# A state-space and attention sandwich: the skip term D·xh moves from TensorE to GpSimd, the decay of the inter-chunk term to ScalarE, and two smaller steps move beside them

## The chip, the cores and the metric

The kernel runs on one core of a Trainium2 chip. The metric is the device time of one execution in microseconds. TensorE is called PE, VectorE DVE, ScalarE ACT, GpSimd POOL and SyncE, which issues most DMAs here, SP, as in the profile.

## The reference, cut to what matters

The input is 8 sequences of 1024 tokens with 256 features. First comes a state-space layer (8 heads of 64, state of 128), then an attention over the 8 sequences at each position with a routed expert layer behind it.

```python
    def step(h, inp):
        dA_t, dtx_t, B_t, C_t = inp
        h = h * dA_t[:, :, None, None] + dtx_t[..., None] * B_t[:, :, None, :]
        y_t = jnp.einsum('bhpn,bhn->bhp', h, C_t)
        return (h, y_t)
    ...
    y = jnp.swapaxes(ys, 0, 1) + D[None, None, :, None] * xh
    y = y.reshape(batch, L, D_INNER) * jax.nn.silu(z)
    return residual + jnp.einsum('bli,di->bld', y, out_proj_w)
...
    attn = jax.nn.softmax(scores, axis=-1)
    ctx = jnp.einsum('bhts,sbhd->tbhd', attn, v).reshape(T, B, C)
```

The kernel does the scan in chunks of 128 tokens. In a chunk, y is the sum of three terms: what the state carried in from earlier chunks gives, scaled by a decay for each token and head (the inter term), what the tokens of the chunk give one another (the intra term), and the skip term D·xh.

## The kernel before, in words

The work is cut into 32 units: chunk by chunk, two of the eight sequences at a time. Each unit goes through seven stages, and a software pipeline runs them with fixed lags in units, [0, 1, 2, 3, 7, 8, 9] for A1, A2, A3, B1, B2, B3, B4: A1 is the input norm, projection and convolution, A2 the chunked scan, A3 the output projection and residual norm, B1 the norm, query, key and value projection of the attention layer, B2 scores, softmax and weighted values, B3 the output projection, B4 the router's logits. One iteration of the pipeline handles a different unit in each stage. Every engine has its own program, in which the steps of the seven stages stand in an order written out by hand; engines meet through semaphores. Nothing is reordered at run time: what stands behind a waiting instruction on its engine waits too. Iterations in which all stages run are a hardware loop, those at either end are written out. After the main loop come a drain, the routing, and the expert layer over sorted tiles.

The steps that matter here, in one iteration and for each of the two sequences r:

- PE multiplies the state into a bank (line 523: pW for r=0, pV for r=1; the inter term), then computes the intra term into pZ (`intra`, lines 525 to 531): for each of four blocks of 128 columns one product of xhT with a diagonal matrix of D (line 527, the skip term) and on top two products of em and dtx (line 529). Each fp32 product is two passes, and shows as two instructions.
- DVE scales the inter term by the decay and writes y (`between`, line 1146), adds the intra term (`within`, line 1153), and later adds the new state (`carry`, line 1159). Around these stand, on DVE, the attention steps: `scores` (lines 1103, 1110, 1185, 1187), `total` (1210, 1212), `context` (1117), the bias add of the projection (`biased`, 1166), the four taps of the convolution (1175).
- POOL multiplies xh by dt (dtx, 1639) and by another decay (wdtx, 1645), divides the attention weights by their sum (1658), spreads them over the values (425, `weighted`, twice an iteration), and multiplies y by silu(z) (1685).
- ACT computes the exponentials em (809), the copies out of PSUM, dt with two table loads (991, 992) and the values' copy (822, `values`).
- At the start of an iteration PE transposes the context cx that DVE's two `context` steps of the iteration before have made (line 491, pY<-ident,cx); in program order it stands ahead of nearly all of PE's other work of that iteration.

The order on DVE late in an iteration is: mask(1), between(0), within(0), taps 1 and 2, carry(0), between(1), within(1), biased(0), carry(1), context(1), biased(1).

Of the kernel before, what the change touches and what calls it, by code (L numbers as in the profile page):

```python
# [75 lines left out]
class Pass:  # L76
# [28 lines left out]
    def tick(self, per, n=0):  # L105

        return self._hold(("tick", per, n), lambda u: u * per + n, per * (max(self.schedule.lags) + self.schedule.units))
# [10 lines left out]
MAIN = Schedule([0, 1, 2, 3, 7, 8, 9], UNITS)  # L118
A1, A2, A3, B1, B2, B3, B4 = MAIN.lags
# [14 lines left out]
def program(nc, a):  # L134
    with ExitStack() as ctx:
# [51 lines left out]
        skip_of, skip = sb("skip_of", [P, XB]), sb("skip", [P, XB, P])  # L187
# [133 lines left out]
        alog_e, skip_ok = sem("alog_e"), sem("skip_ok")  # L321
# [115 lines left out]
        def _(sp):  # L437
# [16 lines left out]
            def body(p):  # L454
                if p.runs(A1) and p.first > A1:
                    sp.wait_ge(xn_ok, p.prev(A1))
                    sp.dma_start(xa[:], x_unit(x_v, p.unit(A1))).then_inc(xa_in, 16)
                if p.runs(A3):
                    sp.wait_ge(x1_ok, p.prev(A3))
                    sp.dma_start(xr[:], x_unit(x_v, p.unit(A3))).then_inc(xr_in, 16)  # L460
                if p.first == B3:
                    sp.wait_ge(eb_ok, 5)
                if p.runs(B3):
                    sp.wait_ge(x0b_ok, p.prev(B3))
                    sp.wait_ge(x1_out, p.prev(B3, 16, 16))
                    sp.dma_start(x1r[:], x_unit(x1_v, p.unit(B3))).then_inc(x1r_in, 16)
                if p.runs(A3):
                    sp.wait_ge(x1_ok, p.now(A3))
                    sp.dma_start(x_unit(x1_v, p.unit(A3)), x1[:]).then_inc(x1_out, 16)
                if p.runs(B4):  # L470
                    sp.wait_ge(hb_ok, p.now(B4))
                    sp.dma_start(x_unit(h_v, p.unit(B4)), h[:]).then_inc(h_out, 16)
# [13 lines left out]
        def _(pe):  # L486
# [19 lines left out]
            pe.wait_ge(skip_ok, 2)  # L506
# [18 lines left out]
            def intra(r, out):  # L525
                for b in range(XB):
                    nc.tensor.matmul(out[:, b * P:(b + 1) * P], xhT[:, b, r, :], skip[:, b, :], start=True, stop=False, skip_group_check=True)  # L527
                    for hd in (2 * b, 2 * b + 1):
                        mm = nc.tensor.matmul(out[:, hd * HD:(hd + 1) * HD], em[:, r, hd, :],  # L529
                                              dtx[:, r, hd * HD:(hd + 1) * HD], start=False, stop=True, skip_group_check=True)  # L530
                return mm
# [267 lines left out]
        def _(act):  # L799
# [16 lines left out]

            def values(p, r, bank):

                act.wait_ge(qkv_ps, p.prev(B1, 2, r + 1))
                for t in range(2):  # L820
                    act.wait_ge(pv_ok[t], p.prev(B2))
                copy(vals[:, ring_of(p.unit(B1)), :, row_of(p.unit(B1), r)].rearrange("p o c s -> p (o c s)"), bank).then_inc(v_sb, 1)  # L822
# [66 lines left out]
            def body(p):  # L889
# [89 lines left out]
                if p.runs(A2):  # L979
                    decays(p, 1).then_inc(exp_ok, 1)  # L980
                if p.runs(A1):
# [11 lines left out]
                if p.runs(B1):  # L993
                    values(p, 0, pY[:, 1, 0:DM])
                if p.runs(B3):
# [54 lines left out]
        def _(dve):  # L1050
# [29 lines left out]
            v.tensor_copy(skip_of[0:HD, :], d_skip[0:HD, 0:NH:2])  # L1080
            v.tensor_copy(skip_of[HD:P, :], d_skip[HD:P, 1:NH:2]).then_inc(skip_ok, 1)
# [4 lines left out]
            dve.wait_ge(skip_ok, 1)  # L1086
            for b in range(XB):
                ins = v.tensor_scalar(skip[:, b, :], ident[:], skip_of[:, b:b + 1], None, ALU.mult)
            ins.then_inc(skip_ok, 1)
# [50 lines left out]
            def between(p, r, bank):  # L1140

                dve.wait_ge(inter_ps, p.prev(A2, 2, r + 1))
                dve.wait_ge(ex_ok, p.now(A2))
                dve.wait_ge(yT_ps, p.now(A3))
                yr = y[:, r, :].rearrange("p (h d) -> p h d", h=NH)
                v.tensor_tensor(yr, bank.rearrange("p (h d) -> p h d", h=NH), ex[:, 1, r, :].unsqueeze(2).to_broadcast([P, NH, HD]),
                                ALU.mult).then_inc(yin_ok, 1)
# [97 lines left out]
            def body(p):  # L1245
# [16 lines left out]
                if p.runs(A1):  # L1262
                    dve.wait_ge(xa_in, p.prev(A1, 16, 16))
                    dve.wait_ge(xn_ok, p.prev(A1))
                    norm_stats(ln_a, lambda n: p.prev(A1, 2, n), xa, st_a, mv_a)
# [13 lines left out]
                if p.runs(B2):  # L1279
                    total(p)  # L1280
                if p.runs(A2):
                    mask(p, 0)
                if p.runs(B3):
                    second_sum(p)
                if p.runs(A1):
# [198 lines left out]
        def _(pool):  # L1484
# [113 lines left out]
            def body(p):  # L1598
# [48 lines left out]

                def decayed(r):
# [134 lines left out]
```

## Time and profile before

| | |
|---|---|
| median of 3 runs | 1721.51 us (1721.41 to 1723.97) |
| the profiled execution | 1722.12 us, span of its instructions 1720.4 us |
| busy share of the span | PE 89%, DVE 76%, POOL 69%, ACT 54% |
| granted TensorE clock, mean | 0.961 |
| DMA | 78.18 MB, mean 45 GB/s |

The span holds the start and the filling of the pipeline (to about 320 us), the iterations in which all stages run (to about 1200 us), the drain (to about 1385 us), and routing and experts. A share over the whole span mixes these, so the rows below are from single stretches. In rows of a timeline the columns are start in us, duration in us, engine, line, operation, output<-inputs, shape and how many instructions are merged; in square brackets stands the idle time ahead of it and what ended it.

### The profile page before, as it was taken

What the parts mean: (1) busy time and instruction counts of PE and PEld (TensorE: products, weight loads), DVE (VectorE), ACT (ScalarE), POOL (GpSimd) and SP (SyncE); (2) the same over time, 40 slices, a digit from 0 to 9 for tenths busy, and PEclk for the clock granted to TensorE, in tenths of its full rate; (3) what the DMA queues carried; (4) which work ended last, traced back from release to release, by engine and by line L of the source; (5) the groups of instructions that cost most, each with busy time, mean ns of one, the idle gap of its engine ahead of it and who ended that gap; (6) DMA issues with size and microseconds to landing.
All of it is one profiled execution on the core that took longest, in us unless ns stands there. A gap on an engine that the chain in (4) does not pass through costs nothing.

```text
span 1720.4 us, 29915 instructions
## 1 busy us (share of the span) xinstructions
PE 1537.5 (89%) x8190; PEld 1164.0 (68%) x8190; DVE 1308.7 (76%) x2609; ACT 929.1 (54%) x1668; POOL 1178.5 (69%) x1366
## 2 busy tenths in 40 slices
PE   2999999999999999999999999999799934888881
PEld 2677667777777777777777777777579933666661
DVE  2455459888888888888888888888867745577775
ACT  2565566666566666665666666665421202455553
POOL 3344448878777778887777788878765616477764
PEclk9899999999999999999999999999899965999996
DMA  3001000010110000111101001110000022234421
GB/s 112 13 19 38 18 18 25 26 32 31 53 38 30 30 30 30 30 32 56 34 30 30 30 30 30 36 55 25 25 31 24 25 110 68 71 109 126 123 96 42
DMA packets 55739, 78.18 MB, mean 45 GB/s; under 512 B 6477, under 2 KB 48128, under 8 KB 55296
## 3 DMA queue, kind: packets, MB, share of 16 engines
q1 hardware_dynamic: 46496, 50.17, 9.1%
q0 software_dynamic: 9184, 27.28, 5.1%
q8 instruction: 30, 0.49, 0.1%
q14 instruction: 29, 0.24, 0.0%
HBM read 52.00 MB, written 26.35 MB: 46 GB/s over the span
## 4 chain that ended last, share of the span: by engine, by line
PE 83%; DVE 5%; issue 4%; ACT 4%; POOL 2%; DMA 1%; SPq 0%; ACTq 0%; DVEq 0%; POOLq 0%
PE pZ L500 7%; PE pX L679 7%; PE pX L500 7%; PE pY L500 6%; PE pZ L529 5%; PE pY L547 5%; PE pW L500 5%; PE pX L764 4%; PE pY L764 4%; PE pZ L527 4%; PE pZ L588 3%; PE pW L690 3%; PE pZ L534 3%; PE pY L491 2%; PE pY L515 2%
## 5 line engine op out<-in xcount | busy, mean ns | idle before, releaser
L425 POOL TENSOR_TENSOR spread<-qkv,pr 128x2048 f32<-128x2048 f32 x52 | 235.3, 4525 | 9.8 <-POOL pr L1658 9.3
L1175 DVE SCALAR_TENSOR_TENSOR pX<-xs,conv_w,pX 128x256 f32<-128x256 f32 x384 | 162.4, 484 | 43.1 <-ACT pX L969 41.9
L1103 DVE TENSOR_TENSOR spread<-qkv 128x2048 f32 (+1 forms) x64 | 152.4, 2382 | 11.4 <-issue 11.4
L1117 DVE TENSOR_REDUCE cx<-spread 128x256 f32<-128x2048 f32 x52 | 118.6, 2281 | 42.7 <-POOL spread L425 42.7
L1110 DVE TENSOR_REDUCE sc<-spread 128x128 f32<-128x2048 f32 x64 | 146.4, 2288 | 2.2
L529 PE MATMUL pZ<-dtx,em 128*128 128x64 f32 x1024 | 142.5, 262 | 0.0
L1639 POOL TENSOR_TENSOR dtx<-xh,dt 128x512 f32<-128x512 f32 x64 | 78.0, 1239 | 90.7 <-ACT xh L928 90.7
L529 PEld LDWEIGHTS pZ<-dtx,em 128*128 128x128 f32 x1024 | 134.9, 192 | 0.0
L679 PE MATMUL pX<-xnT,w_in 128*128 128x256 f32 x512 | 120.6, 390 | 2.0 <-ACT xnT L944 2.0
L500 PE MATMUL pY<-w_qkv,xbT 128*128 128x256 f32 (+1 forms) x376 | 120.5, 457 | 1.4 <-ACT xbT L887 1.4
L500 PE MATMUL pZ<-w_out,yT 128*128 128x256 f32 x512 | 117.9, 384 | 1.1 <-ACT yT L846 1.1
L500 PE MATMUL pX<-w_in,xnT 128*128 128x512 f32 x256 | 117.6, 603 | 0.0
L1652 POOL TENSOR_TENSOR state<-state,ex 128x512 f32 (+1 forms) x64 | 66.9, 1045 | 68.4 <-PE pW L523 44.7
L822 ACT COPY qkv<-pY 128x256 f32 (+1 forms) x62 | 39.0, 629 | 133.0 <-PE pY L500 133.0
L527 PE MATMUL pZ<-skip,xhT 128*128 128x128 f32 x512 | 109.2, 295 | 0.3 <-DVE y L1153 0.3
L679 PEld LDWEIGHTS pX<-xnT,w_in 128*128 128x128 f32 x512 | 97.6, 196 | 16.1 <-ACT xnT L944 3.1
L500 PEld LDWEIGHTS pZ<-w_out,yT 128*128 128x128 f32 x512 | 96.2, 193 | 13.7 <-ACT yT L846 1.5
L527 PEld LDWEIGHTS pZ<-skip,xhT 128*128 128x128 f32 x512 | 82.5, 191 | 31.2 <-issue 30.1
L500 PEld LDWEIGHTS pY<-w_qkv,xbT 128*128 128x128 f32 x376 | 69.0, 190 | 50.0 <-issue 45.0
L547 PE MATMUL pY<-ident,state 128*128 128x128 f32 x384 | 93.4, 413 | 0.0
L547 PEld LDWEIGHTS pY<-ident,state 128*128 128x128 f32 x384 | 92.4, 336 | 0.0
L1123 DVE TENSOR_TENSOR em<-em,pV 128x1024 f32<-128x1024 f32 x64 | 76.1, 1190 | 20.2 <-ACT em L809 20.2
(339 smaller groups left out, 4161.8 us busy)
## 6 DMA issues: line engine op xcount, KB each, us to landing
xa<-in_x SPq DMA_DIRECT2D x32, 256.0 KB, 2.8
xr<-in_x SPq DMA_DIRECT2D x32, 256.0 KB, 3.2
rows_d<-x SPq DMA_DIRECT2D x32, 256.0 KB, 2.2
x1r<-rows_d SPq DMA_DIRECT2D x32, 256.0 KB, 3.1
rows_d<-h SPq DMA_DIRECT2D x32, 256.0 KB, 2.2
qkv<-in_w SPq DMA_DIRECT2D x2, 2048.0 KB, 9.9
w_in<-in_w_in SPq DMA_DIRECT2D x1, 1288.0 KB, 5.5
out<-y,idx POOLq DMA_INDIRECT x71, 2.5
```

The source lines that it names most:

```text
L425: engine.tensor_tensor(into[:, r, :, :].rearrange("p (h d) s -> p h d s", d=AD), vals[:, ring_of(p.unit(B2)), :, :].rearrange("p o (h d) s ...
L500: mm = nc.tensor.matmul(out, lhs(k), weights[:, k, start_col:start_col + cols], start=(k == 0), stop=(k == kn - 1))
L527: nc.tensor.matmul(out[:, b * P:(b + 1) * P], xhT[:, b, r, :], skip[:, b, :], start=True, stop=False, skip_group_check=True)
L529: mm = nc.tensor.matmul(out[:, hd * HD:(hd + 1) * HD], em[:, r, hd, :], dtx[:, r, hd * HD:(hd + 1) * HD], start=False, stop=True, skip_gro ...
L547: mm = nc.tensor.matmul(out[:, c, r, :], late[:, r, c * P:(c + 1) * P, s], ident[:], start=(s == 0), stop=(s == ROWS - 1), skip_group_chec ...
L679: mm = nc.tensor.matmul(xT_v[:, b, :, :], w_in[:, k, COL_X + b * P:COL_X + (b + 1) * P], xnT[:, k, :, :], start=(k == 0), stop=(k == KC - 1))
L764: mm = nc.tensor.matmul(out, rowsT[:, c, r, :], weights[:, bass.ds(e, 1), c, :], start=False, stop=(c == KC - 1), skip_group_check=True)
L1103: v.tensor_tensor(prod[:, r, :, :], qk[:, group_of(p.unit(B2)), DM:2 * DM], qk[:, slot_of(p.unit(B2), r), 0:DM].to_broadcast([P, ROWS, DM] ...
L1110: v.tensor_reduce(sc[:, r, :, :].rearrange("p h s -> p s h"), prod[:, r, :, :].rearrange("p s (h d) -> p s h d", d=AD), AX.X, ALU.add).the ...
L1117: v.tensor_reduce(cx[:, r, :], weigh[:, r, :, :], AX.X, ALU.add).then_inc(cx_ok, 1)
L1175: ins = v.scalar_tensor_tensor(xT_v[:, b, :, :], xs[:, b, :, k:k + P], conv_w[:, b, k:k + 1], xT_v[:, b, :, :], ALU.mult, ALU.add)
L1639: ins = g.tensor_tensor(by_heads(dtx, r), by_heads(xh, r), dt[:, r, :].unsqueeze(2).to_broadcast([P, NH, HD]), ALU.mult)
```

## The change

The skip term leaves PE: the four products of line 527 fall away for each r, and each product of em and dtx now writes its 64 columns alone. In its place POOL writes y = D·xh for both r in one instruction, right behind wdtx, after PE has transposed the previous y. The inter term is no longer scaled by DVE while it is copied: ACT scales it in place in its PSUM bank (`grown`, eight instructions of 64 columns for each r, one for each head, because the scale is one column of ex), and DVE's `between` becomes a plain add of that bank to y, of the same shape as before. The division of the attention weights moves from POOL to DVE, behind the reciprocal. The input statistics (`norm_stats` on xa) move from the front of DVE's iteration to the middle of the iteration before, as a stage A0 of its own; the pipeline becomes one iteration longer. On POOL the four small steps of `shifted` for A3 move behind the first `weighted`. On SP the store of h goes first and the load of xa goes behind the load of x1r. The preparation of the diagonal D matrices at the start falls away.

```diff
-MAIN = Schedule([0, 1, 2, 3, 7, 8, 9], UNITS)
-A1, A2, A3, B1, B2, B3, B4 = MAIN.lags
+MAIN = Schedule([0, 1, 2, 3, 4, 8, 9, 10], UNITS)
+A0, A1, A2, A3, B1, B2, B3, B4 = MAIN.lags
...
             def intra(r, out):
                 for b in range(XB):
-                    nc.tensor.matmul(out[:, b * P:(b + 1) * P], xhT[:, b, r, :], skip[:, b, :], start=True, stop=False, skip_group_check=True)
                     for hd in (2 * b, 2 * b + 1):
                         mm = nc.tensor.matmul(out[:, hd * HD:(hd + 1) * HD], em[:, r, hd, :],
-                                              dtx[:, r, hd * HD:(hd + 1) * HD], start=False, stop=True, skip_group_check=True)
+                                              dtx[:, r, hd * HD:(hd + 1) * HD], start=True, stop=True)
...
+            def grown(p, r, bank):
+
+                act.wait_ge(inter_ps, p.prev(A2, 2, r + 1))
+                act.wait_ge(ex_ok, p.now(A2))
+                for hd in range(NH):
+                    ins = nc.scalar.activation(bank[:, hd * HD:(hd + 1) * HD], bank[:, hd * HD:(hd + 1) * HD], ACT.Copy, scale=ex[:, 1, r, hd:hd + 1])
+                ins.then_inc(inex_ok, 1)
...
             def between(p, r, bank):
 
-                dve.wait_ge(inter_ps, p.prev(A2, 2, r + 1))
-                dve.wait_ge(ex_ok, p.now(A2))
-                dve.wait_ge(yT_ps, p.now(A3))
-                yr = y[:, r, :].rearrange("p (h d) -> p h d", h=NH)
-                v.tensor_tensor(yr, bank.rearrange("p (h d) -> p h d", h=NH), ex[:, 1, r, :].unsqueeze(2).to_broadcast([P, NH, HD]),
-                                ALU.mult).then_inc(yin_ok, 1)
+                dve.wait_ge(inex_ok, p.prev(A2, 2, r + 1))
+                dve.wait_ge(skip_ok, p.now(A2))
+                v.tensor_tensor(y[:, r, :], bank, y[:, r, :], ALU.add).then_inc(yin_ok, 1)
...
                 if p.runs(B2):
                     total(p)
+                    dve.wait_ge(rden_ok, p.now(B2))
+                    v.tensor_tensor(pr[:], pr[:], rden[:].unsqueeze(3).to_broadcast([P, 2, AH, ROWS]), ALU.mult).then_inc(pr_ok, 1)
...
+                if p.runs(A2):
+                    pool.wait_ge(yT_ps, p.now(A3))
+                    g.tensor_tensor(y[:, :, :].rearrange("p r (h d) -> p r h d", h=NH), xh[:, :, :].rearrange("p r (h d) -> p r h d", h=NH),
+                                    d_skip[:].unsqueeze(1).unsqueeze(3).to_broadcast([P, 2, NH, HD]), ALU.mult).then_inc(skip_ok, 1)
...
-                if p.runs(A3):
-                    shifted(p, A3, ln_c, var_c, rs_c, nm_c, mv_c)
                 if p.runs(B2):
-                    pool.wait_ge(rden_ok, p.now(B2))
-                    g.tensor_tensor(pr[:], pr[:], rden[:].unsqueeze(3).to_broadcast([P, 2, AH, ROWS]), ALU.mult).then_inc(pr_ok, 1)
                     pool.wait_ge(v_sb, p.prev(B1, 2))
                     pool.wait_ge(pr_ok, p.now(B2))
                     weighted(g, p, 0)
+                if p.runs(A3):
+                    shifted(p, A3, ln_c, var_c, rs_c, nm_c, mv_c)
```

On ACT, late in the loop's iteration, from the second exponential em to the silu of xhT, this stood before:

```order
L809 ACTIVATE em<-pY 128x1024
...
L983 ACTIVATE dt_e<-dt_in 128x16
...
L814 ACTIVATE s<-s,nm_c,rs_c 128x256 x2
...
L991 ACT_TABLE_LOAD
L991 ACTIVATE dt<-dt_e 128x16
L992 ACT_TABLE_LOAD
L992 ACTIVATE table<-half 128x1
...
L822 COPY qkv<-pY 128x256
...
L814 ACTIVATE s<-s,nm_f,rs_f 128x256 x2
...
L1001 ACTIVATE xhT<-pX 128x1024
```

and this stands there now:

```order
L806 ACTIVATE em<-pY 128x1024
L819 ACTIVATE pW<-pW,ex 128x64 x8
...
L989 ACTIVATE dt_e<-dt_in 128x16
...
L811 ACTIVATE s<-s,nm_c,rs_c 128x256 x2
...
L997 ACT_TABLE_LOAD
L997 ACTIVATE dt<-dt_e 128x16
L998 ACT_TABLE_LOAD
L998 ACTIVATE table<-half 128x1
...
L827 COPY qkv<-pY 128x256
L819 ACTIVATE pV<-pV,ex 128x64 x8
...
L811 ACTIVATE s<-s,nm_f,rs_f 128x256 x2
...
L1009 ACTIVATE xhT<-pX 128x1024
```

Two groups of eight small instructions have come in, the second of them behind all of dt's steps and behind the first copy of the values.

On DVE, in the middle of the iteration, from the sum of the weights to the first context step, this stood before (em is mask(0), the second s the second sum with its statistics):

```order
L1210 TENSOR_REDUCE den<-pr 128x32
L1212 RECIPROCAL rden<-den 128x32
L1123 TENSOR_TENSOR em<-em,pV 128x1024
L1203 TENSOR_TENSOR s<-pZ,x0b 128x512
L1056 BN_STATS st_f<-s 128x6 x2
...
L1060 BN_AGGR mv_f<-st_f 128x2 x2
...
L1175 SCALAR_TENSOR_TENSOR pX<-xs,conv_w,pX 128x256 x2
...
L1292 TENSOR_TENSOR dt_in<-pZ,dt_bias 128x16
L1117 TENSOR_REDUCE cx<-spread 128x256
```

and this now:

```order
L1209 TENSOR_REDUCE den<-pr 128x32
L1211 RECIPROCAL rden<-den 128x32
L1277 TENSOR_TENSOR pr<-pr,rden 128x256
L1125 TENSOR_TENSOR em<-em,pV 128x1024
L1202 TENSOR_TENSOR s<-pZ,x0b 128x512
L1064 BN_STATS st_f<-s 128x6 x2
...
L1068 BN_AGGR mv_f<-st_f 128x2 x2
...
L1064 BN_STATS st_a<-xa 128x6 x2
...
L1068 BN_AGGR mv_ab<-st_a 128x2 x2
...
L1293 TENSOR_TENSOR dt_in<-pZ,dt_bias 128x16
L1119 TENSOR_REDUCE cx<-spread 128x256
```

The division has come in ahead of mask(0), and the statistics of xa, which stood at the front of the iteration, ahead of the taps and the first context step.

## Rows read from the trace of the kernel before

**Rows 1.** Window, us, busy us (instructions) of PE, weight loads, DVE, ACT, POOL; clock, DMA.
```profile
1068.00:1104.00 36.00, 36.00 (x200) 26.52 (x199) 31.98 (x57) 22.82 (x41) 28.05 (x36) 1.00 0.11 36
```
**Rows 2.** Timeline of PE: the transposes of cx in three iterations.
```profile
321.75 0.66 PE L491 MATMUL pY<-ident,cx 128*128 128x128 f32 x4
...
703.48 0.66 PE L491 MATMUL pY<-ident,cx 128*128 128x128 f32 x4
...
1199.73 0.66 PE L491 MATMUL pY<-ident,cx 128*128 128x128 f32 x4
```
**Rows 3.** Timeline of PE: inter term and first half of the intra term.
```profile
726.35 1.13 PE L523 MATMUL pW<-state,cb 128*128 x2
727.31 0.38 PE L527 MATMUL pZ<-skip,xhT 128*128 128x128 f32 x2
727.53 0.56 PE L529 MATMUL pZ<-dtx,em 128*128 128x64 f32 x4
727.93 0.44 PE L527 MATMUL pZ<-skip,xhT 128*128 128x128 f32 x2
...
729.94 2.80 PE L500 MATMUL pY<-w_qkv,xbT 128*128 128x512 f32 x8
```
**Rows 4.** Timeline of ACT in the same iteration.
```profile
726.46 1.02 ACT L809 ACTIVATE em<-pY 128x1024 f32<-128x1024 f32 x1 [1.04 <-PE pY L518]
727.38 0.21 ACT L983 ACTIVATE dt_e<-dt_in 128x16 f32<-128x16 f32 x1
...
731.40 0.20 ACT L992 ACTIVATE table<-half 128x1 f32<-128x1 f32 x1
733.19 0.62 ACT L822 COPY qkv<-pY 128x256 f32 x1 [1.58 <-PE pY L500]
733.60 1.08 ACT L814 ACTIVATE s<-s,nm_f,rs_f 128x256 f32<-128x256 f32 x2
```
**Rows 5.** Timeline of DVE: end of one iteration, late steps of the next.
```profile
699.55 0.68 DVE L1166 TENSOR_TENSOR qkv<-pY,qkv_b 128x512 f32 x1
...
700.75 2.28 DVE L1117 TENSOR_REDUCE cx<-spread 128x256 f32<-128x2048 f32 x1
...
729.73 0.68 DVE L1146 TENSOR_TENSOR y<-pW,ex 128x512 f32<-128x512 f32 x1
730.52 0.69 DVE L1153 TENSOR_TENSOR y<-pZ,y 128x512 f32<-128x512 f32 x1
```
**Rows 6.** Timelines of DVE and PE where PE waited for the context.
```profile
1231.67 2.28 DVE L1117 TENSOR_REDUCE cx<-spread 128x256 f32<-128x2048 f32 x1
...
1234.09 0.63 PE L491 MATMUL pY<-ident,cx 128*128 128x128 f32 x4 [1.03 <-DVE cx L1117]
```
**Rows 7.** Groups of ACT instructions: count, busy us, mean ns, idle before.
```profile
L809 ACT ACTIVATE em<-pY 128x1024 f32<-128x1024 f32 x64 | 65.0, 1016 | 33.9 <-PE pY L518 33.9
L969 ACT ACTIVATE pX<-pX,conv_b,conv_w 128x256 f32<-128x256 f32 x128 | 63.6, 534 | 2.2
...
L814 ACT ACTIVATE s<-s,nm_c,rs_c 128x256 f32<-128x256 f32 x64 | 34.6, 589 | 4.3 <-POOL nm_c L1547 4.3
...
L978 ACT COPY cb_new<-pW 128x512 f32<-128x512 f32 x32 | 18.8, 586 | 23.6 <-PE pW L690 23.6
...
L954 ACT ACTIVATE pr<-sc 128x256 f32<-128x256 f32 x26 | 10.6, 408 | 1.7 <-DVE sc L1187 1.7
```
**Rows 8.** POOL's timeline, then line 1187 on DVE (ns min/median/max).
```profile
716.24 2.23 POOL L1645 TENSOR_TENSOR wdtx<-dtx,ex 128x512 f32<-128x512 f32 x2
...
721.85 4.52 POOL L425 TENSOR_TENSOR spread<-qkv,pr 128x2048 f32<-128x2048 f32 x1 [0.42 <-POOL pr L1658]
...
L1187 DVE TENSOR_TENSOR sc<-sc,mx x32: 424/495/1108, 262.0 to 1361.8; 128x256 f32<-128x256 f32 x32
```
**Rows 9.** Timeline of PE while the pipeline fills: two waits.
```profile
73.74 1.12 PE L534 MATMUL pZ<-wdtx,cb 128*128 128x512 f32 x2 [0.25 <-DVE state L1159]
...
189.75 0.66 PE L491 MATMUL pY<-ident,xb 128*128 128x128 f32 x4 [0.92 <-ACT xb L814]
```

More of the change, by code:

```diff
@@ L105, in tick @@
     def tick(self, per, n=0):
-        return self._hold(("tick", per, n), lambda u: u * per + n, per * (max(self.schedule.lags) + self.schedule.units))
+        return self._hold(("tick", per, n), lambda u: (u - self.schedule.lags[1]) * per + n, per * (max(self.schedule.lags) + self.schedule.units))
     def prev(self, lag, per=1, n=0):
@@ L186, in program @@
         pool_held, dve_held = sb("pool_held", [P, 24]), sb("dve_held", [P, 24])
-        skip_of, skip = sb("skip_of", [P, XB]), sb("skip", [P, XB, P])
         table = sb("table", [P, 1])
@@ L320, in program @@
         consts, prep, zeroed = sem("consts"), sem("prep"), sem("zeroed")
-        alog_e, skip_ok = sem("alog_e"), sem("skip_ok")
+        alog_e, skip_ok, inex_ok = sem("alog_e"), sem("skip_ok"), sem("inex_ok")
         xa_in, xr_in, x1r_in, x1_out, h_out = (sem(n) for n in ("xa_in", "xr_in", "x1r_in", "x1_out", "h_out"))
@@ L454, in body @@
             def body(p):
-                if p.runs(A1) and p.first > A1:
-                    sp.wait_ge(xn_ok, p.prev(A1))
-                    sp.dma_start(xa[:], x_unit(x_v, p.unit(A1))).then_inc(xa_in, 16)
+                if p.runs(B4):
+                    sp.wait_ge(hb_ok, p.now(B4))
+                    sp.dma_start(x_unit(h_v, p.unit(B4)), h[:]).then_inc(h_out, 16)
                 if p.runs(A3):
@@ L466, in body @@
                     sp.dma_start(x1r[:], x_unit(x1_v, p.unit(B3))).then_inc(x1r_in, 16)
+                if p.runs(A0) and p.first > A0:
+                    sp.wait_ge(xn_ok, p.now(A1))
+                    sp.dma_start(xa[:], x_unit(x_v, p.unit(A0))).then_inc(xa_in, 16)
                 if p.runs(A3):
@@ L469, in body @@
                     sp.dma_start(x_unit(x1_v, p.unit(A3)), x1[:]).then_inc(x1_out, 16)
-                if p.runs(B4):
-                    sp.wait_ge(hb_ok, p.now(B4))
-                    sp.dma_start(x_unit(h_v, p.unit(B4)), h[:]).then_inc(h_out, 16)
             MAIN.run(sp, body)
@@ L505, in _ @@
             pe.wait_ge(prep, 1)
-            pe.wait_ge(skip_ok, 2)
             def args(p, r):
@@ L980, in body @@
                     decays(p, 1).then_inc(exp_ok, 1)
+                    grown(p, 0, pW)
                 if p.runs(A1):
@@ L994, in body @@
                     values(p, 0, pY[:, 1, 0:DM])
+                if p.runs(A2):
+                    grown(p, 1, pV)
                 if p.runs(B3):
@@ L1079, in _ @@
             dve.wait_ge(alog_e, 1)
-            v.tensor_copy(skip_of[0:HD, :], d_skip[0:HD, 0:NH:2])
-            v.tensor_copy(skip_of[HD:P, :], d_skip[HD:P, 1:NH:2]).then_inc(skip_ok, 1)
             v.tensor_scalar(neg_a[:], neg_a[:], -1.0, None, ALU.mult).then_inc(route, 1)
@@ L1085, in _ @@
             dve.wait_ge(consts, 1)
[L1086 to L1089, printed above, removed]
             for c in range(KC):
@@ L1261, in body @@
                     rest(p, 0, cum_rows)
[L1262 to L1265, printed above, removed]
                 if p.runs(A2):
@@ L1284, in body @@
                     second_sum(p)
+                if p.runs(A0):
+                    dve.wait_ge(xa_in, p.prev(A0, 16, 16))
+                    dve.wait_ge(xn_ok, p.now(A1))
+                    norm_stats(ln_a, lambda n: p.prev(A0, 2, n), xa, st_a, mv_a)
                 if p.runs(A1):
@@ L1646, in body @@
                     ins.then_inc(wdtx_ok, 1)
+                if p.runs(A2):
+                    pool.wait_ge(yT_ps, p.now(A3))
+                    g.tensor_tensor(y[:, :, :].rearrange("p r (h d) -> p r h d", h=NH), xh[:, :, :].rearrange("p r (h d) -> p r h d", h=NH),
+                                    d_skip[:].unsqueeze(1).unsqueeze(3).to_broadcast([P, 2, NH, HD]), ALU.mult).then_inc(skip_ok, 1)
                 def decayed(r):
```

## The prediction

> **What bounds the kernel now.** I read the busy time by windows first. With all stages running PE is busy for all of a 36 us window, at full clock, against 31.98 us of DVE, 28.05 of POOL and 22.82 of ACT [rows 1]. A busy PE need not be a PE at its peak, so next comes its timeline. The transposes of cx start at 321.75, 703.48 and 1199.73 [rows 2]; 38.17 us divides the first distance into ten iterations and the second into thirteen. So 23 iterations run at 38.17 us each, as regular as a sequence that waits for nobody. While the pipeline fills, PE does wait, in the first units for DVE's new state and later 0.92 us for ACT's xb [rows 9]. The other question is how near the others are behind PE. DVE's second context step ends at 700.75 + 2.28 = 703.03, and PE transposes its result at 703.48 [rows 5, 2]. A hand-over from DVE to PE takes 1234.09 - 1231.67 - 2.28 = 0.14 us where PE did wait [rows 6]. That leaves 0.31 us of slack on this edge: PE is the bound, with DVE's chain right behind it.
>
> **What the change removes.** In the first half of the intra term, block starts run from 727.31 to 729.94, 2.63 us. The four passes of em and dtx take 727.93 - 727.53 = 0.40 us of issue, so four blocks take 1.60 and the skip products the other 1.03 us [rows 3]. Twice an iteration this is 2.06 us: PE alone would run at 36.11 us. (The mean duration of a product, longer, is no price, since they overlap.)
>
> **What it adds on ACT.** Sixteen small activations an iteration, PSUM to PSUM, 64 columns, with one scale read from SBUF. No row shows one. The nearest is the convolution's, PSUM to PSUM, 256 columns, scale and bias from SBUF: 534 ns; a pair occupies 63.6/64 = 0.994 us, so neighbours overlap by 2 x 534 - 994 = 74 ns [rows 7]. An operand from SBUF costs (589 - 408)/2 = 91 ns, by the norm with two and the exponential with none, and a column (1016 - 586)/512 = 0.84 ns [rows 7]. So 534 - 91 - 192 x 0.84 = 282 ns each, p = 208 ns from one to the next. From below: the 16-column activation takes 0.21 us and the next could start after 0.11 (the pitch at the next row), so with 48 columns more d = 0.25, p = 0.15. From above: two operands, from SBUF, 589 - 161 = 428 ns, p = 0.34. I take 0.208, because the convolution differs from it in least.
>
> The Trainium skill (ScalarE: Activation LUTs, What ACT_TABLE_LOAD costs) gives 186 ns + 0.833 ns a column, about 93 ns more for each pointer operand, and 93 ns of overlap. That is an estimate of 332 ns and p = 239 ns, with which the chain below would be 37.64 us and the whole 1700. The trace agrees with its 93 ns (91 by the rows), but not with one price for both memories: 534 ns in PSUM against 589 in SBUF.
>
> **Where these lie.** ACT has room, but the second group lies on a chain. I count from the start of PE's cx transposes (703.48). PE executes no product of the intra term between them and em, so the change leaves that distance alone.
> - em starts at 22.98 (726.46), as before. The first group can start when the inter term has ended, 726.35 + 1.13 = 727.48, so at 24.04 with 0.04 to hand over, my estimate, as ACT follows PE closely at em too [rows 3, 4].
> - It takes 8p. Then dt and its two table loads, from 727.38 to 731.60, less the 0.10 by which small steps overlap: 4.12; the values' copy 0.41 [rows 4]; before, ACT waited 1.58 us there, now it does not.
> - The second group takes 7p + d; its input, the second inter term, PE finishes before ACT gets there.
> - A hand-over (0.14), then on DVE between(1) 0.79 (as 729.73 to 730.52), within(1), biased(0) and carry(1) at 0.60 each (two of them 699.55 to 700.75), context(1) 2.28, a hand-over 0.14 [rows 5, 6]. Then PE can transpose cx again.
>
> The sum is 22.98 + 1.06 + 4.12 + 0.41 + 5.15 + 15p + d = 33.72 + 15p + d. With p = 0.208 and d = 0.282 it is 37.12 us. This is above PE's 36.11, so it becomes the bound: PE waits 1.0 us an iteration at cx, and **half of the gain goes to a new wait behind ACT.** The iteration gains 1.05 us.
>
> **What is covered.** DVE gets the division, at about the 424 ns of line 1187 with the same shape and two SBUF inputs [rows 8]; the statistics of xa (about 1 us) only move, into the time in which DVE waits for POOL. DVE's own work, 31.98 of 36 us or 33.9 an iteration, becomes 34.3, below 37.12. Line 1187 also takes up to 1108 ns [rows 8], beside POOL's work; the division stands beside POOL's new multiply and may lose as much, or more. By busy time DVE has 37.1 - 34.3 = 2.8 us to spare; part of that are gaps, so I take half, 1.4 us, as what it may be late before between(1) is late for it. If that is gone, each further 0.1 us costs 2.3 us of the whole. POOL's multiply of 1024 columns should take what wdtx takes for as many, 2.23 us. wdtx ended at 718.47, so `weighted` could start at 720.7, where it started at 721.85 [rows 8], since `shifted` and the division are no longer ahead of it. POOL then has 28.05 x 38.17/36 = 29.7 + 2.2 - 0.6 = 31.3 us an iteration, under 37. The load of xa has several us between xn and its use. The extra iteration at the start holds one load and its statistics, which stood there before too: nothing.
>
> **The sum.** The first two units of filling gain nothing, since the new state on DVE ends the wait [rows 9] and the late ACT group takes what PE gives back. Four units of filling have no cx to wait for and gain 2.06 us each: 8.2. The two in between gain 1.0 each: 2.0. 23 iterations gain 1.05: 24.2. For the start (smaller preparation) and the tail (POOL reordered) I count nothing. 34.4 us from the profiled execution's 1722.1 gives 1687.7; the median lies 0.6 lower: **1687 us.**
>
> **The rivals.**
> - *The full gain.* At the lower price, p = 0.15, d = 0.25, the chain is 36.2, no longer than PE's own 36.11, and 25 x 2.06 + 8.2 = 60 is gained: 1661. For it: the small steps beside them are that cheap [rows 4]. Against: they read no operand from SBUF. Chance 0.20.
> - *A dearer copy.* Priced from the exponential, SBUF to SBUF, with one operand, a copy is 408 + 91 - 161 = 338 ns, p about 0.24 [rows 7]. The chain is 37.66, and 25 x 0.51 + 8.2 = 21 is gained: 1700. Against: the convolution's row says that PSUM is cheaper. Chance 0.15.
> - *DVE late.* The division waits for the whole of POOL's multiply beside it, 2.2 us. That is 0.8 more than I grant DVE: the chain is 37.9, 25 x 0.25 + 8.2 = 14 is gained, 1707; with a second such wait nothing is. For it: line 1187's spread, 424 to 1108 ns [rows 8]. Against: its median is 495. Chance 0.09.
> - *Slower.* The scaled copy costs what the SBUF rows with two operands do, p = 0.34, d = 0.43: the chain is 39.25, 1.08 above before, and 25 x 1.08 - 8.2 = 19 is lost: 1740. It decides from 15p + d = 4.45, p about 0.27. For it: the chain has no other slack. Against: one operand, in PSUM. Chance 0.10.
>
> The Trainium skill (SBUF — State Buffer, SBUF: two separate sides) has a rule that speaks for the third: a DVE instruction with two SBUF inputs and a POOL instruction exclude each other for the whole instruction. The spread of line 1187 agrees with it [rows 8].
>
> **How the numbers follow.** The forecast, 1676 to 1695, has 0.46. The range reaches to the full gain's middle below and past the dearer copy above: 1663 to 1707. A measurement can tell about 0.2%, 3.4 us, from no change. Faster 0.86, same 0.04, slower 0.10.
>
> **What would show it.** Right: no line 527; cx transposes about 37.1 us apart, with about 1 us of PE idle ahead of each, put down to DVE's context; ACT's copies about 0.28 us, 0.21 apart; DVE waiting at between(1) for ACT. If PE is without gaps at 36.1, the copies were cheaper or the chain shorter; if DVE shows no wait at between(1) and PE still waits for cx, DVE's division or its lock is the cause. Wrong altogether would be a PE wait elsewhere, for y, h or the new state.

## The result and the profile after

The changed kernel takes 1698.47 us (median of 4, 1698.09 to 1701.56) against 1722.46 for the kernel before on the same chip: a ratio of 0.9865, 95% interval 0.9853 to 0.9877. The forecast was 1687, in a range of 1663 to 1707. The profiled execution is 1698.09 us long with a span of 1696.4, 24.0 us less than before.

First the place where the main term was forecast. The timeline of PE, three transposes of cx, which answer to [rows 2]:

```profile
312.30 0.63 PE L490 MATMUL pY<-ident,cx 128*128 128x128 f32 x4 [0.52 <-DVE cx L1119]
...
683.25 0.66 PE L490 MATMUL pY<-ident,cx 128*128 128x128 f32 x4 [0.43 <-DVE cx L1119]
...
1165.71 0.63 PE L490 MATMUL pY<-ident,cx 128*128 128x128 f32 x4 [0.52 <-DVE cx L1119]
```

The distances are ten iterations of 37.10 us and thirteen of 37.11; before they were 38.17. PE, which waited for nobody, now waits 0.43 us at cx for DVE in every iteration. The rest of the chain, in the iteration that starts at 683.25: PE, ACT, DVE and POOL (answers to [rows 3 to 5] and [rows 8]):

```profile
706.34 1.12 PE L521 MATMUL pW<-state,cb 128*128 x2
707.30 1.90 PE L526 MATMUL pZ<-dtx,em 128*128 128x64 f32 x16
709.03 2.80 PE L499 MATMUL pY<-w_qkv,xbT 128*128 128x512 f32 x8
...
712.52 1.02 PE L521 MATMUL pV<-state,cb 128*128 x2
```

```profile
706.45 1.02 ACT L806 ACTIVATE em<-pY 128x1024 f32<-128x1024 f32 x1 [1.03 <-PE pY L516]
707.50 1.73 ACT L819 ACTIVATE pW<-pW,ex 128x64 f32<-128x64 f32 x8
709.09 0.27 ACT L989 ACTIVATE dt_e<-dt_in 128x16 f32<-128x16 f32 x1
...
713.28 0.62 ACT L827 COPY qkv<-pY 128x256 f32 x1
713.68 1.71 ACT L819 ACTIVATE pV<-pV,ex 128x64 f32<-128x64 f32 x8
```

```profile
709.26 0.69 DVE L1146 TENSOR_TENSOR y<-pW,y 128x512 f32<-128x512 f32 x1 [0.36 <-ACT pW L819]
...
715.42 0.69 DVE L1146 TENSOR_TENSOR y<-pV,y 128x512 f32<-128x512 f32 x1 [0.81 <-ACT pV L819]
...
718.02 2.27 DVE L1119 TENSOR_REDUCE cx<-spread 128x256 f32<-128x2048 f32 x1
```

```profile
697.85 1.90 POOL L1651 TENSOR_TENSOR y<-xh,d_skip 128x1024 f32<-128x1024 f32 x1
700.39 4.53 POOL L424 TENSOR_TENSOR spread<-qkv,pr 128x2048 f32<-128x2048 f32 x1 [0.64 <-DVE pr L1277]
```

Read them in order of time: PE ends the second inter product at 713.54; ACT, whose steps for dt and its tables lasted until 713.28, is then in the values' copy and scales the product from 713.68 on; DVE has waited 0.81 us when it gets it, and five DVE steps later PE gets cx at 720.36. The groups of instructions give a scaled copy's mean duration and DVE's division:

```profile
L819 ACT ACTIVATE pW<-pW,ex 128x64 f32<-128x64 f32 x256 | 55.1, 303 | 1.0
L819 ACT ACTIVATE pV<-pV,ex 128x64 f32<-128x64 f32 x256 | 54.8, 309 | 1.6 <-PE pV L521 1.6
...
L1277 DVE TENSOR_TENSOR pr<-pr,rden 128x256 f32<-128x256 f32 x26 | 12.7, 488 | 0.9
```

With the same two views of both traces the span divides as follows (a unit's beginning is the first product of da on PE; the first begins at 41.7 us before and at 40.3 after, the last at 1198.9 and 1164.3):

| stretch | before, us | after, us | difference |
|---|---|---|---|
| to the first unit | 41.7 | 40.3 | -1.4 |
| two filling iterations | 63.7 | 65.3 | +1.6 |
| five more | 5 x 35.73 | 5 x 33.94 | -8.9 |
| one in between | 36.84 | 35.61 | -1.2 |
| 23 iterations | 23 x 38.17 | 23 x 37.10 | -24.6 |
| last unit's beginning to the end | 521.4 | 532.0 | **+10.6** |

Up to the last unit the gain is 34.6 us, where 34.4 were forecast (some of its parts differ and cancel, as said below). Then 10.6 us are lost where the prediction counted nothing. That loss, and whether 37.11 us is what it was said to be, are what the experiments are about.

**The drained iterations.** Between 1249 and 1342 us only the attention stages run. PE's transposes of h stood 20.4 us apart in the drain before (line 491 in these rows of the kernel before, then line 490 in those of the changed kernel):

```profile
1304.91 0.60 PE L491 MATMUL pW<-ident,h 128*128 128x128 f32 x4
...
1325.37 0.60 PE L491 MATMUL pW<-ident,h 128*128 128x128 f32 x4
```

```profile
1269.08 0.60 PE L490 MATMUL pW<-ident,h 128*128 128x128 f32 x4
...
1294.96 1.06 PE L490 MATMUL pW<-ident,h 128*128 128x128 f32 x4
...
1316.93 0.60 PE L490 MATMUL pW<-ident,h 128*128 128x128 f32 x4
...
1341.90 0.60 PE L490 MATMUL pW<-ident,h 128*128 128x128 f32 x4
```

The distances now are 25.9, 22.0 and 25.0 us. The timelines of SP's queue, ACT and PE in the first of them:

```profile
1285.36 0.39 SPq L456 DMA_DIRECT2D rows_d<-h  x1
1286.29 0.39 SPq L465 DMA_DIRECT2D x1r<-rows_d  x1
...
1289.53 1.09 ACT L811 ACTIVATE x0b<-x1r,mrb 128x256 f32<-128x256 f32 x2 [9.00 <-DMA x1r<-rows_d]
1290.53 0.56 ACT L847 COPY cxT<-pY 128x512 f32<-128x512 f32 x1
...
1291.15 0.61 PE L581 MATMUL pZ<-o_b,rows_of_part 128*128 128x512 bf16 x1 [4.26 <-ACT cxT L847]
```

SP's pass now begins with the store of h, which waits for h, and the load of x1r stands behind it. With all stages running h is ready early in a pass; in the drain it is ready last. So the load goes out at 1286.29, ACT waits 9.00 us for it, the copy of cxT stands behind that, and PE waits 4.26 us. What follows is seen in two windows of PE's clock:

```profile
1281.00:1287.00 6.00, 5.89 (x25) 5.70 (x24) 4.58 (x4) 0.00 (x0) 3.86 (x2) 1.00 0.12 41
...
1291.20:1293.20 2.00, 2.00 (x5) 1.61 (x6) 1.44 (x4) 0.21 (x1) 0.20 (x1) 0.50 0.00 0
```

After the wait the granted clock is 0.50, the lower level of 1.2 GHz, where it was 1.00 ahead of it. So this wait of PE cost more than its length. Over the four drained intervals (before 1284.5 to 1366.3, after 1248.7 to 1341.9) PE's idle time rose from 5.6 to 12.5 us and its busy time from 76.2 to 80.8, at a clock of 0.92 before and 0.85 after.

### The profile page after: what moved, and what is told of

Read it like the earlier page. It is cut to its first block and busy times, and to the rows that moved or that the text cites. A ratio compares the mean times of both kernels' runs of the same rounds, so it can differ in the third digit from the quotient of the medians.

```text
span 1696.4 us, 29334 instructions
## 1 busy us (share of the span) xinstructions
PE 1494.0 (88%) x7678; PEld 1111.3 (66%) x7678; DVE 1331.0 (78%) x2629; ACT 1031.4 (61%) x2180; POOL 1205.9 (71%) x1372
## 5 line engine op out<-in xcount | busy, mean ns | idle before, releaser
L1640 POOL TENSOR_TENSOR dtx<-xh,dt 128x512 f32<-128x512 f32 x64 | 65.5, 1045 | 133.8 <-ACT xh L933 133.8
L1105 DVE TENSOR_TENSOR spread<-qkv 128x2048 f32 (+1 forms) x64 | 150.8, 2356 | 10.6 <-issue 10.6
L526 PEld LDWEIGHTS pZ<-dtx,em 128*128 128x128 f32 x1024 | 124.1, 192 | 32.0 <-issue 28.9
L526 PE MATMUL pZ<-dtx,em 128*128 128x64 f32 x1024 | 121.5, 272 | 0.6 <-DVE y L1152 0.6
L917 ACT ACTIVATE sz<-pX 128x1024 f32<-128x1024 f32 x32 | 32.8, 1025 | 103.9 <-PE pX L499 103.9
L544 PE MATMUL pY<-ident,state 128*128 128x128 f32 x384 | 93.2, 413 | 0.0
L1689 POOL TENSOR_TENSOR y<-y,sz 128x1024 f32<-128x1024 f32 x32 | 75.6, 2363 | 16.0 <-DVE y L1152 16.0
L806 ACT ACTIVATE em<-pY 128x1024 f32<-128x1024 f32 x64 | 65.0, 1016 | 33.9 <-PE pY L516 33.9
```

What stands on the lines that cost most here:

```text
L544: mm = nc.tensor.matmul(out[:, c, r, :], late[:, r, c * P:(c + 1) * P, s], ident[:], start=(s == 0), stop=(s == ROWS - 1), skip_group_chec ...
L1105: v.tensor_tensor(prod[:, r, :, :], qk[:, group_of(p.unit(B2)), DM:2 * DM], qk[:, slot_of(p.unit(B2), r), 0:DM].to_broadcast([P, ROWS, DM] ...
L1689: g.tensor_tensor(y[:], y[:], sz[:], ALU.mult).then_inc(y_ok, 1)
```

## The experiments

The theory: the iteration is a chain from PE through ACT's second group of copies and DVE to cx, and the tail's loss is SP's new order. Rivals: DVE or PE is the bound, and the tail's loss comes of POOL's new order or of the division.

**SP's order.** Both edits take the store of h from the beginning of SP's pass to its end, the second only where the output stage has ended. The second one:

```diff
-                if p.runs(B4):
+                if p.runs(B4) and p.runs(A3):
                     sp.wait_ge(hb_ok, p.now(B4))
                     sp.dma_start(x_unit(h_v, p.unit(B4)), h[:]).then_inc(h_out, 16)
...
+                if p.runs(B4) and not p.runs(A3):
+                    sp.wait_ge(hb_ok, p.now(B4))
+                    sp.dma_start(x_unit(h_v, p.unit(B4)), h[:]).then_inc(h_out, 16)
             MAIN.run(sp, body)
```

Last everywhere:

> The changed kernel, with the store of h back at the end of SP's pass, behind the load of x1r, in every pass. Theory (the tail's loss is SP's order): in the drained passes the load of x1r stands behind a store that waits for h, so ACT's x0b and then cxT and PE come late; with the old order the h transposes there are 20.4 us apart again (25.9, 22.0 and 25.0 now), 11 us are won back and the time is 1687 to 1688; the iteration stays at 37.11. First rival (the order was moved for the steady passes: POOL waits for the old h to be stored before it writes the new one): the tail wins its 11 us, but the period grows by some tenths, up to the 1.84 us that POOL waited before, and 23 of these take back 5 to 30 us: 1693 to 1715. Second rival (the tail's loss comes of the new order on POOL or of the division): the tail stays as it is, 1698.

Last in the drain alone:

> The changed kernel, with the store of h back at the end of SP's pass only in passes in which the convolution's output stage no longer runs (the drained ones). Theory: as the run above, 1687 to 1688, with an iteration of 37.11 whatever the order is worth there. Rival (POOL or the division): 1698.

Last everywhere gave 1700.81 us (ratio 0.9875, 0.9860 to 0.9891), last in the drain alone 1687.72 (0.9799, 0.9786 to 0.9813). In both, the drained intervals are 20.4 us again (the first 22.0). In the first the iteration grew to 37.60 us. Its POOL and PE timelines say why:

```profile
873.57 1.28 POOL L1558 TENSOR_TENSOR h<-s,ln_g 128x512 f32<-128x512 f32 x1 [1.81 <-DMA rows_d<-h]
...
876.25 0.66 PE L490 MATMUL pW<-ident,h 128*128 128x128 f32 x4 [0.50 <-POOL h L1560]
```

So both theory and first rival hold: the new place of the store is worth 0.49 us an iteration, 11 us in 23, and costs about as much in the drain (four intervals take 93.2 us in place of 83.2 in both runs). The prediction priced neither; they cancel to within about 2 us.

**One copy less in the chain.** On ACT the second group goes ahead of the values' copy (the store as in the run before):

```diff
+                if p.runs(A2):
+                    grown(p, 1, pV)
                 if p.runs(B1):
                     values(p, 0, pY[:, 1, 0:DM])
-                if p.runs(A2):
-                    grown(p, 1, pV)
```

> As the run above, and ACT does its second group of eight scaled copies ahead of the values' copy. Theory (the iteration is the chain through ACT's second group): the copy's 0.41 us leaves the chain, the period falls from 37.11 to 36.70, PE's wait at the cx transposes falls from 0.43 to about 0.03, and 23 iterations win 9.4 us: 1678. Rival (PE is the bound as it stands, its 0.43 us at cx being only a hand-over with a longer price than I took): the period stays at 37.1 and the time at 1687. Second rival (the values' copy, now 1.7 us later, is waited for by PE's next use of its bank or by POOL): a new PE wait, 37.0 to 37.5.

It gave 1685.05 us (0.9782, 0.9769 to 0.9795), with 37.03 us an iteration (37.09 in the run that it starts from) and 0.35 us of PE waiting at cx: neither the 36.70 of the theory nor no gain at all. Its ACT and PE timelines:

```profile
859.46 1.02 PE L524 MATMUL pV<-state,cb 128*128 x2
...
860.52 1.73 ACT L822 ACTIVATE pV<-pV,ex 128x64 f32<-128x64 f32 x8 [0.21 <-PE pV L524]
```

The group now waits for PE's second inter product. A second chain, from PE's own work up to that product, lay less than 0.1 us behind the first. The prediction had said of it only that PE finishes it "before ACT gets there".

**Both chains shorter.** The store as above; on PE the second inter product goes ahead of the first new-state products; on ACT the second group goes ahead of the table load behind dt.

```diff
+                    inter(p, 1, pV[:, :]).then_inc(inter_ps, 1)
...
                     new_state(0, pZ[:, 1, :]).then_inc(st_ps, 1)
...
-                    inter(p, 1, pV[:, :]).then_inc(inter_ps, 1)
...
                     nc.scalar.activation(dt[:], dt_e[:], ACT.Ln, bias=1.0).then_inc(soft, 1)
+                if p.runs(A2):
+                    grown(p, 1, pV)
+                if p.runs(A1):
                     nc.scalar.activation(table[:], half[:, 0:1], ACT.Silu)
...
-                if p.runs(A2):
-                    grown(p, 1, pV)
```

> The store of h last in the drained passes only, PE's second inter product ahead of the first new-state products, and ACT's second group of scaled copies between the logarithm for dt and the table load behind it. In the run with that group ahead of the values' copy the period fell by only 0.08 us, because the group then waited for PE's second inter product, which ended at 30.15 us. Theory (the iteration is PE's work up to that product, then ACT's group, then DVE's 5.2 us up to cx): the product ends 0.86 us earlier, the group starts at 29.5, the chain comes to 36.2 and PE is the bound at 36.4 (37.03 less the 0.35 that it waits at cx and the 0.20 that the transposes take longer behind a wait); the time is 1685 - 23 x 0.64 = 1670. Rival (DVE's or POOL's own work is the bound behind it): 36.7 to 37.0, 1677 to 1685. Second rival (what PE now gives later, the new state, is waited for by DVE's carry, or the table load is late for PE's xh): a new PE wait and no gain.

1668.97 us (0.9697, 0.9684 to 0.9710). The window from 500 to 1100 us shows a PE without idle time again (the first figure behind the length), at 36.47 us an iteration, and DVE close behind it with 580.35 of 600 us:

```profile
500.00:1100.00 600.00, 600.00 (x3214) 440.90 (x3212) 580.35 (x1058) 459.53 (x989) 511.10 (x574) 1.00 0.11 35
```

This is the fastest version of the study, 29.5 us below the changed kernel: about 11 by the drain, 15 by the chains, the rest at the ends of the pipeline.

**The price of the copies.** Once each copy is cut in two halves of 32 columns, once the scale is a number (which leaves the decay of the inter term out).

```diff
-                for hd in range(NH):
-                    ins = nc.scalar.activation(bank[:, hd * HD:(hd + 1) * HD], bank[:, hd * HD:(hd + 1) * HD], ACT.Copy, scale=ex[:, 1, r, hd:hd + 1])
+                for n in range(2 * NH):
+                    part_ = slice(n * HD // 2, (n + 1) * HD // 2)
+                    ins = nc.scalar.activation(bank[:, part_], bank[:, part_], ACT.Copy, scale=ex[:, 1, r, n // 2:n // 2 + 1])
```

> The changed kernel, with each scaled copy of 64 columns done as two of 32, so 32 an iteration in place of 16 for the same data. Theory (ACT's copies lie on the chain that sets the iteration): by 0.84 ns a column a half-copy starts 0.177 us after its neighbour (0.204 for a whole one), each group of eight becomes 2.8 us in place of 1.7, both groups count in full, and the period grows by 2.3 to 2.4 us to 39.5; the time is 1698 + 25 x 2.4 = 1757. Rival (ACT has 14 us to spare an iteration and PE or DVE is the bound): the period grows by under 0.5 us, under 1712.

```diff
-                    ins = nc.scalar.activation(..., ACT.Copy, scale=ex[:, 1, r, hd:hd + 1])
+                    ins = nc.scalar.activation(..., ACT.Copy, scale=1.0)
```

> The changed kernel, whose scaled copies take the number 1.0 as their scale in place of one read from SBUF (so the output lacks the decay on the inter term). It measures the price of that operand, a term of the prediction's sum. Theory (91 ns an operand, as two of the prediction's rows give; the copies lie on the chain): a copy becomes 215 ns and the next starts after 0.11; the second group, which can start at 30.35 us when PE's inter product ends, is 0.7 us shorter, the chain is 36.3 us, PE is the bound at 36.4, and the time is 1698 - 23 x 0.7 = 1682. Rival (the operand's price is in the latency and not in the pitch of neighbours): the copies stay 0.20 apart, the period at 37.0, 1696.

The halves gave 1804.02 us (1.0485, 1.0470 to 1.0499), 40.97 us an iteration where 39.5 were expected. They start 0.17 us apart, as priced. The other 1.5 us follow PE's clock. Its timeline, and then windows:

```profile
903.15 0.98 PE L490 MATMUL pY<-ident,cx 128*128 128x128 f32 x4 [2.04 <-DVE cx L1120]
```

```profile
901.20:903.10 1.90, 0.00 (x0) 0.00 (x0) 1.90 (x2) 0.00 (x0) 1.90 (x2) 1.00 0.00 0
903.10:904.10 1.00, 0.95 (x5) 0.87 (x6) 1.00 (x4) 0.00 (x0) 1.00 (x1) 0.62 0.70 245
904.10:905.10 1.00, 1.00 (x6) 1.00 (x5) 0.96 (x6) 0.60 (x2) 0.88 (x4) 0.50 0.47 98
905.10:906.10 1.00, 1.00 (x2) 0.34 (x2) 0.86 (x5) 0.57 (x1) 0.84 (x4) 0.50 0.88 242
906.10:907.10 1.00, 1.00 (x3) 0.38 (x2) 0.70 (x1) 0.00 (x0) 1.00 (x1) 0.68 0.63 193
907.10:908.10 1.00, 1.00 (x4) 0.52 (x3) 1.00 (x1) 0.00 (x0) 0.92 (x2) 1.00 0.03 9
```

Behind the wait of 2.04 us the granted clock falls to 0.50 (1.2 GHz), and the transposes and the projection up to y end 1.45 us later after cx than in the changed kernel, 6.04 against 4.59 us. Behind 0.43 us of waiting the clock stayed at 1.00.

With a number as the scale: 1678.80 us (0.9746, 0.9730 to 0.9762), 36.38 us an iteration, and PE idle nowhere between 500 and 1100 us. The groups of ACT in that window:

```profile
L819 ACT ACTIVATE pW<-pW 128x64 f32<-128x64 f32 x136 | 17.4, 238 | 0.5
L819 ACT ACTIVATE pV<-pV 128x64 f32<-128x64 f32 x128 | 16.4, 238 | 6.7 <-PE pV L521 6.7
```

A copy is 238 ns, and the next starts after 0.106 us. In the changed kernel the starts of a row lie 0.199 us apart in the first group and 0.196 in the second (above, eight of them fill the 1.59 us from 707.50 to 709.09, where dt's step starts). So the operand, 0.090 to 0.093 us of it, is nearly half of a copy's price in a row of them. PE alone needs 36.38 us, not 36.11.

**The removal alone.** The kernel before without its skip products, so without D·xh:

```diff
-                    nc.tensor.matmul(out[:, b * P:(b + 1) * P], xhT[:, b, r, :], skip[:, b, :], start=True, stop=False, skip_group_check=True)
...
-                                              dtx[...], start=False, stop=True, skip_group_check=True)
+                                              dtx[...], start=True, stop=True)
```

> The kernel before, with the skip products simply left out (so the output lacks the D times xh term) and nothing else changed. It measures what leaving PE's products is worth where nothing comes in their place. By the prediction's price, 1.03 us a half, the period falls from 38.17 to 36.11, and 23 iterations and some seven units of filling win 60 us: 1661. By the price read off the changed kernel, 0.90 a half, it falls to 36.37, and 54 us are won: 1668. Rival (DVE's chain, which ended 0.31 us ahead of PE, becomes the bound at once): the period is 37.8, and about 15 us are won: 1707.

1691.18 us (0.9816, 0.9802 to 0.9829): the iteration is 37.0 us, 1.2 of the 1.8 us that PE gives back. None of the three figures was right. The waits of POOL, DVE and PE between 500 and 1100 us (total, count, longest):

```profile
POOL dtx L1638 <- ACT xh L927: 45.1, 16, 2.8
POOL h L1556 <- DMA rows_d<-h: 29.2, 16, 1.8
DVE cx L1116 <- POOL spread L425: 27.4, 16, 1.7
POOL var_c L1546 <- DVE mv_c L1059: 13.6, 16, 0.9
PE pW L491 <- POOL h L1558: 2.7, 16, 0.2
```

DVE waits at its first context step for POOL's product, which stands behind POOL's small steps and division, and the first of the small steps waits for DVE's statistics: a ring. From the context step round to the next statistics DVE takes 29.85 us (856.75 to 886.60) and waits for no other engine on the way; 0.34 us of it are idle for nothing that the profile shows; from there to the next context step POOL takes 7.16 (to 893.76). The sum is the iteration, 37.01. The store of h, in its old place here, is a rival: POOL waits 1.8 us for it, and PE's only wait is for h. But behind that wait POOL still waits 2.8 us for ACT's xh and 0.9 for DVE, so the store doesn't hold up the ring. Moving the division and the small steps, which the prediction put down as covered, may be what opens the ring; the kernel before was not run with that order. Two runs on the changed kernel and one on the fastest version ask what POOL's old order is worth there.

**POOL's order.** The division back on POOL; then also the small steps ahead of it; then both in the fastest version. The second (on DVE the division falls away):

```diff
+                if p.runs(A3):
+                    shifted(p, A3, ln_c, var_c, rs_c, nm_c, mv_c)
                 if p.runs(B2):
+                    pool.wait_ge(rden_ok, p.now(B2))
+                    g.tensor_tensor(pr[:], pr[:], rden[:].unsqueeze(3).to_broadcast([P, 2, AH, ROWS]), ALU.mult).then_inc(pr_ok, 1)
                     pool.wait_ge(v_sb, p.prev(B1, 2))
                     pool.wait_ge(pr_ok, p.now(B2))
                     weighted(g, p, 0)
-                if p.runs(A3):
-                    shifted(p, A3, ln_c, var_c, rs_c, nm_c, mv_c)
```

> The changed kernel, with the division of pr back on POOL, right ahead of its product. Theory: DVE waits 0.37 and 0.81 us for ACT at its two sums, so 0.4 us more or less there changes nothing; POOL starts the product 0.4 us later, DVE's first context step has that much to give: the period stays at 37.1, the time at 1698. Rival (the division on POOL makes a ring of DVE and POOL again, as in the kernel before without its skip products, where it came to 37.0 us): the period rises by the 0.6 us that the division takes there, to 37.7, 1712. Second rival (DVE is the bound): the period falls by 0.4, 1688.

> As the run above, and the small steps of the norm (shifted) are ahead of the division and the product on POOL again, as in the kernel before; POOL keeps its multiply by D. Theory (the ring of DVE and POOL): the multiply ends at 16.5 us after the cx transposes, the small steps at 18.0, the division at 18.7, so the product starts at 19.1 instead of 17.1 and ends at 23.65; DVE's first context step starts at 23.7 instead of 22.25, and of these 1.45 us its waits for ACT take up 1.18: the period becomes 37.4, and the time 1698 + 24 x 0.3 = 1705. Rival (POOL's order is worth nothing): 37.1, 1698. Second rival (the delay is not taken up by DVE's waits, since they move along): 38.5, 1730.

> The run with the second inter product first (36.48 us an iteration, 1669), with the division on POOL and the norm's small steps ahead of it and of the product, as in the kernel before. Theory (a ring of DVE and POOL, 37.0 us in the kernel before without its skip products, is the next bound: DVE's mean and deviation, POOL's small steps, division and product, DVE's context steps and round to the next scores): the period is 37.1, with DVE waiting for POOL's product and PE waiting, and the time is 1669 + 24 x 0.62 = 1684, with the few us that filling lost too in that order 1688. Rival (POOL's order is worth nothing, as the unchanged 37.11 us of the run with that order and the kernel as changed would have it): 36.5 and 1669 to 1673.

The division alone: 1696.45 us (0.9850, 0.9835 to 0.9865) and 37.09 us an iteration, so its place is worth nothing in this kernel. Both: 1703.04 us (0.9894, 0.9879 to 0.9909); the iteration is 37.11 as in the changed kernel, not 37.4, and most of the 4.5 us is lost in filling, where one iteration is 37.35 us instead of 33.94. Neither run gave the tail back: from the last unit's beginning it is 530.3 and 532.5 us, against 532.0 in the changed kernel and 522.2 with the store last in the drain. But it is another 37.11: DVE no longer waits for ACT, it waits 1.8 us for POOL at each first context step, and PE waits 0.2 us for DVE's new state. Both in the fastest version: 1691.60 us (0.9828, 0.9811 to 0.9844), 37.05 us an iteration in place of 36.47, with the same waits:

```profile
POOL dtx L1642 <- ACT xh L936: 57.4, 16, 3.6
DVE cx L1123 <- POOL spread L424: 28.2, 16, 1.8
PE pZ L534 <- DVE state L1162: 3.7, 16, 0.2
```

This is not the ring of the kernel before: with the multiply by D in its queue POOL no longer waits for DVE's statistics. It is a longer loop through four engines, read in one iteration: POOL from dtx to the end of its product (843.04 to 856.29, where DVE starts), DVE on to its first new state (865.02, where PE starts), PE on to the projection that ACT waits for (874.59), and ACT on to xh (880.09, where POOL starts dtx again). That is 13.25 + 8.73 + 9.57 + 5.50 = 37.05 us. POOL's small steps and division lie on it, 2.5 us from 849.21 to 851.73.

So three limits lay within about 0.1 us of one another: ACT's chain at 37.11, PE's inter product with the copies behind it at 37.03, and, if POOL keeps its order, the loop through POOL at 37.05 to 37.11. Which wait shows in a trace says which of them came last, not how far away the next is. The statistics of xa at their old place were not tried: DVE would wait there for an xn that ACT writes later in the same pass.

## Why the prediction was right, and where it was not

**The iteration** is right: 37.12 us forecast, 37.11 measured, by the chain as it was laid out. Term by term: em at 23.20 us after the cx transposes (22.98), the first group 1.05 after it (1.06), 8p = 1.59 (1.66), dt and its tables 4.19 (4.12), the values' copy 0.40 (0.41), the second group 1.71 (1.74), and 4.97 to the next transposes (5.15). The price of a copy, p = 0.199 and 0.196 in the two groups against 0.208, carried it, and the operand's 91 ns in it are 90 to 93 by the run without one. What the prediction did not see is that the second inter product was as tight.

The Trainium skill (ScalarE: Activation LUTs, What ACT_TABLE_LOAD costs) has about 93 ns for a pointer operand; that run agrees in the distance between starts (90 to 93 ns), not in the duration (238 against 303 to 309 ns, 65 to 71). The estimate from its figures for these copies in PSUM, 332 ns and 0.239 us, is above the 303 to 309 ns and 0.196 to 0.199 us measured, as the convolution's row had suggested; the measurement decides.

**What PE gives back** was over-priced: the removed products were taken at 1.03 us a half by the starts of blocks, but sixteen passes of em and dtx in a row take 1.73 us, not 1.60, so a half saves 0.90. PE's wait at cx is therefore 0.43 us, not 1.0, and em comes 0.22 later after the transposes, which take longer behind a wait. While the chain sets the iteration this changes nothing. In filling, 1.79 us an iteration were gained, not 2.06, over five iterations, not four: 8.9 us against 8.2.

**What was counted as nothing** failed. The step is "For the start (smaller preparation) and the tail (POOL reordered) I count nothing": the start gained 1.4 us, and the tail lost 10.6, not by POOL but by SP, whose store of h the prediction passed over. In the iterations the same store won 0.49 us each (the run with the store last everywhere); without it the forecast of 37.12 would have failed too, at 37.60. So it is in part luck that the iteration came out as forecast: a move that the sum does not hold took the store out of its way. The two filling iterations that were to gain nothing lost 1.6 us; PE waits 1.86 us there for DVE's new state, where it waited 0.25 before [rows 9]:

```profile
72.14 2.08 PE L531 MATMUL pZ<-wdtx,cb 128*128 128x512 f32 x2 [1.86 <-DVE state L1158]
...
103.87 1.12 PE L531 MATMUL pZ<-wdtx,cb 128*128 128x512 f32 x2 [1.86 <-DVE state L1158]
```

What makes the state later was not tried. That the gain up to the last unit came within 0.2 us of the forecast is luck too: the start's gain and this loss cancel, and five filling iterations that gained less stand for four that were to gain more.

**What was covered** was covered: DVE's division took 0.49 us and cost nothing, and POOL's multiply 1.90 (2.23 forecast). The new order on POOL won 4.5 us, most of them in filling, and nothing in the iterations as they stand; with the old one, the loop of 37.05 us would have held up the fastest version.

**The rivals.** The full gain did not come, since the copies cost what was said; the run with a number as scale shows the iteration it would have had, 36.38. (That rival's chain of 36.2 us, which the prediction calls no longer than PE's 36.11, is 0.1 longer by its own numbers; nothing hangs on it.) DVE late did not come: line 1186, the counterpart of line 1187 [rows 8], did slow down to a median of 872 ns, but DVE had 0.36 and 0.81 us of waiting to spend.

## What to carry to other kernels

When a DMA that waits for its data is moved ahead of others on its queue, read when that data is ready in every regime, steady, filling and draining: here one move won 11 us and lost as much, and choosing its place by regime keeps the gain. When work leaves the bound, list every chain that was within the gain of it, each with its length; here a second stood within 0.1 us, so shortening the one that shows in the trace gave less than 0.1 us, and shortening two at once gave 0.6. A wait that two runs share need not be the same limit: follow it round until it closes, and see whether the parts add up to the iteration. Small operations with a scale read from memory are priced by the distance between starts in a row of them.

## What was not expected of the hardware

A wait of PE can cost more than its length: behind 2.04 us (halved copies) and 4.26 us (drain) the granted clock was 0.50, 1.2 GHz, and the first of these cost 1.5 us on top; behind 0.43 us it stayed at 1.00. The length alone does not say which: of the two waits of 1.86 us while the changed kernel fills, the clock is at the lower level behind the first and at the upper behind the second.

```profile
72.10:73.10 1.00, 0.96 (x1) 0.50 (x2) 0.90 (x2) 0.54 (x2) 0.00 (x0) 0.50 0.00 0
...
103.80:104.80 1.00, 0.93 (x2) 0.30 (x2) 0.59 (x2) 1.00 (x3) 0.00 (x0) 1.00 0.02 7
```

The scale operand read from SBUF nearly doubled the distance between starts of 64-column copies, from 0.106 us to between 0.196 and 0.199, while their duration rose by little over a quarter, 238 to about 306 ns: the price in a row of neighbours is not the price of one.
